# First attention of a hybrid block: scores one step later, four buffers of features and values, the reciprocal at the head of VectorE's next step

### What does this kernel compute?

```python
q = feature_map(x @ Wq.T + bq); k = feature_map(x @ Wk.T + bk)   # elu + 1, 16 heads of 16
v = x @ Wv.T + bv
kv_cum = jnp.cumsum(jnp.einsum('bhtd,bhte->bhtde', k, v), axis=2)
numerator = jnp.einsum('bhtd,bhtde->bhte', q, kv_cum)
denominator = jnp.einsum('bhtd,bhtd->bht', q, jnp.cumsum(k, axis=2))
out = numerator / jnp.maximum(denominator, EPS)[..., None]
x = x + out @ Wo.T + bo
...
logits = layernorm(x) @ router_w.T + router_b     # start of the mixture of experts
```

### Which lines change?

Scores, state and heads of a tile move from lag 2 to lag 3 behind the load, so the pipeline is six steps deep and not five. phi and the values get four buffers each; GpSimd makes qm in a step of its own, after both inverse roots. On TensorE the step becomes: transposes, first half of the scores, query and key projection, value projection, carried state, output projection, logits, second half of the scores, and the rest as before. On VectorE clamp, reciprocal and scaling of the former tile open the step, ahead of the first mask; the additions of y and of the logits follow the second mask. PLACE, the second part of the routing, is done in one step and not two.

```diff
-    LX, LA, LB, LC, LD, LE = 0, 1, 2, 3, 4, 5
+    LX, LA, LM, LB, LC, LD, LE = 0, 1, 2, 3, 4, 5, 6
...
-        phi = B.sb("a_phi", [P, 2, 4, P])
+        phi = B.sb("a_phi", [P, 4, 4, P])
...
-        vz = B.sb("a_vz", [P, 2, 2 * PR, 80])
+        vz = B.sb("a_vz", [P, 4, 2 * PR, 80])
...
+                    if live(LX):
+                        i = it
+
+                        at_least(pool, ln_chain, 3 * i + 3)
+                        pool.tensor_tensor(rstd[:, par:par + 1], mv[:, par, 1:2], core.minus_half[:, :], ALU.pow).then_inc(ln_rstd, 1)
                     if live(LC):
                         i, q = it - LC, (par + LC) % 2
 
                         at_least(pool, x_chain, 4 * i + 4)
                         pool.tensor_tensor(rstd2[:, q:q + 1], mv2[:, q, 1:2], core.minus_half[:, :], ALU.pow).then_inc(r_rstd, 1)
-                    if live(LX):
-                        i = it
-
-                        at_least(pool, ln_chain, 3 * i + 3)
-                        pool.tensor_tensor(rstd[:, par:par + 1], mv[:, par, 1:2], core.minus_half[:, :], ALU.pow).then_inc(ln_rstd, 1)
-                    if live(LA):
-                        i, q = it - LA, (par + LA) % 2
+                    if live(LM):
+                        i, q = it - LM, (par + LM) % 2
 
                         at_least(pool, phi_ready, i + 1)
 
                         at_least(pool, s_psum, 8 * (i - 1))
                         for half in range(2):
-                            ins = pool.tensor_tensor(qm[:, q, half, :, :], phi[:, q, half:half + 1, :].to_broadcast([P, 2, P]),
+                            ins = pool.tensor_tensor(qm[:, q, half, :, :], phi[:, (u - LM) % 4, half:half + 1, :].to_broadcast([P, 2, P]),
                                                      cst[:, C_PARITY:C_PARITY + 2].unsqueeze(2).to_broadcast([P, 2, P]), ALU.mult)
                         ins.then_inc(qm_ready, 1)
...
-                    at_least(pe, s_ready, 2 * min(max(it - LB, 0), NT) if isinstance(it, int) else 2 * (it - LB))
-                    at_least(pe, v_ready, min(it - LA, NT) if isinstance(it, int) else it - LA)
-                    if live(LC):
-                        i, q = it - LC, (par + LC) % 2
-                        at_least(pe, o_ready, i + 1)
-                        at_least(pe, x_chain, 4 * (i - 1) + 1)
-                        for k in range(KD):
-                            ins = pe.matmul(b_y, oT[:, q, k, :], wo[:, k, :], start=(k == 0), stop=(k == KD - 1))
-                        ins.then_inc(y_psum, 1)
-                    if live(LE):
-                        i = it - LE
-                        at_least(pe, xrT_ready, i + 1)
-                        at_least(pe, logits_read, i)
-                        if u == DONE + 2 and live(LE + GT + 1):
-                            routing.count(pe, turn - 1, b_counts)
-                        for k in range(KD):
-                            ins = pe.matmul(b_logits, xrT[:, k, :], rw[:, k, :], start=(k == 0), stop=(k == KD - 1))
-                        ins.then_inc(logits_psum, 1)
+
+                    at_least(pe, s_ready, 2 * min(it - LB, NT))
+                    at_least(pe, x_chain, 4 * min(it - 1 - LC, NT - 1) + 1)
+                    at_least(pe, logits_read, it - LE)
+                    if u == (DONE + 3) % GT and live(LE + GT + 2):
+                        routing.wait_counts_taken(pe, turn - 1 - (DONE + 3) // GT)
                     if live(LB):
                         i, q = it - LB, (par + LB) % 2
                         at_least(pe, qm_ready, i + 1)
-                        scores(i, q, 0)
+                        scores(q, (u - LB) % 4, 0)
                     if live(LA):
                         i, q = it - LA, (par + LA) % 2
                         at_least(pe, turned_ready, it - LA + 1)
...
                                 ins = pe.matmul(b_qk[:, P * g:P * g + P], wqk[:, k, P * g:P * g + P], turned[:, par, 0, k, :],
                                                 start=(k == 0), stop=(k == KD - 1))
                         ins.then_inc(qk_psum, 1)
+                        if live(LB):
+                            at_least(pe, s_ready, 2 * (it - LB) + 1)
+                        at_least(pe, v_ready, i)
+                        for k in range(KD):
+                            ins = pe.matmul(b_v, turned[:, par, 0, k, :], wv[:, k, :], start=(k == 0), stop=(k == KD - 1))
+                        ins.then_inc(v_psum, 1)
                     if live(LB):
                         i, q = it - LB, (par + LB) % 2
 
                         at_least(pe, o_ready, i)
                         at_least(pe, st_ready, i)
                         if (u - LB) % 8 != 0:
-                            carried(u, q)
+                            carried((u - LB) % 4)
 
                         at_least(pe, s_ready, 2 * i + 1)
-                        if live(LC):
-                            at_least(pe, x_chain, 4 * (it - LC) + 1)
-                        if live(LE):
-                            at_least(pe, logits_read, it - LE + 1)
+                        at_least(pe, v_ready, min(it - LA + 1, NT))
+                    if live(LC):
+                        i, q = it - LC, (par + LC) % 2
+                        at_least(pe, o_ready, i + 1)
+                        for k in range(KD):
+                            ins = pe.matmul(b_y, oT[:, q, k, :], wo[:, k, :], start=(k == 0), stop=(k == KD - 1))
+                        ins.then_inc(y_psum, 1)
+                    if live(LE):
+                        i = it - LE
+                        at_least(pe, xrT_ready, i + 1)
                         if u == DONE + 2 and live(LE + GT + 1):
-                            routing.wait_counts_taken(pe, turn - 1)
-                        scores(i, q, 1)
+                            routing.count(pe, turn - 1, b_counts)
+                        for k in range(KD):
+                            ins = pe.matmul(b_logits, xrT[:, k, :], rw[:, k, :], start=(k == 0), stop=(k == KD - 1))
+                        ins.then_inc(logits_psum, 1)
+                    if live(LB):
+                        i, q = it - LB, (par + LB) % 2
+                        scores(q, (u - LB) % 4, 1)
                         heads(u, q, 0)
...
-                    if live(LA):
-                        i, q = it - LA, (par + LA) % 2
-                        if not live(LB):
-                            if live(LC):
-                                at_least(pe, x_chain, 4 * (it - LC) + 1)
-                        at_least(pe, v_ready, i)
-                        for k in range(KD):
-                            ins = pe.matmul(b_v, turned[:, par, 0, k, :], wv[:, k, :], start=(k == 0), stop=(k == KD - 1))
-                        ins.then_inc(v_psum, 1)
...
                 def step(it, u, turn, live):
                     par = u % 2
                     route(0, u, turn, live)
+                    if live(LC):
+                        i, q = it - LC, (par + LC) % 2
+                        dve.wait_ge(o_psum, i + 1)
+                        dve.tensor_scalar(den[:, :], b_o[:, 256:512], DEN_EPS, None, ALU.max).then_inc(o_chain, 1)
+                        dve.wait_ge(o_chain, 2 * i + 1)
+                        dve.reciprocal(rec[:, :], den[:, :]).then_inc(o_chain, 1)
+                        dve.wait_ge(o_chain, 2 * i + 2)
...
+                        at_least(dve, y_psum, i - 1)
+                        dve.tensor_tensor(oT[:, q, :, :].rearrange("p k t -> p (k t)"), b_o[:, 0:256], rec[:, :], ALU.mult).then_inc(o_ready, 1)
+                    route(1, u, turn, live)
                     if live(LB):
                         mask(it - LB, 0)
-                    route(1, u, turn, live)
+                    route(2, u, turn, live)
+                    if live(LX):
+                        if isinstance(it, int) and it in (0, 5):
...
+                            dve.wait_ge(x_here, 16 if it == 0 else 64)
+                        variance(x[:, it, :], stats[:, par, :], mv[:, par, :], ln_chain, 3 * it)
+                    route(3, u, turn, live)
                     if live(LC):
...
+                        i = it - LC
                         dve.tensor_tensor(x[:, i, :], x[:, i, :], bias_o[:, :], ALU.add).then_inc(biased, 1)
...
+                    if live(LA):
+                        i, q = it - LA, (par + LA) % 2
+                        at_least(dve, v_psum, i + 1)
...
+                        at_least(dve, st_psum, i - 3)
+                        at_least(dve, o_psum, i - 3)
+                        dve.tensor_tensor(vz[:, (u - LA) % 4, :, 0:64].rearrange("p a (c e) -> p a c e", c=4)[:, :, 0:4:3, :],
+                                          b_v.rearrange("p (a c e) -> p a c e", a=2 * PR, c=2),
+                                          bias_v[:, :].rearrange("p (a c e) -> p a c e", a=2 * PR, c=2), ALU.add).then_inc(v_ready, 1)
+                    if live(LX):
+                        at_least(dve, ln_rstd, it + 1)
...
```

(102 more changed lines are left out.)

### What does the profiler show before the change?

The page is one execution under the profiler, slowest core; times in us unless marked ns, Lnnn a source line. Parts: engine busy times, 40 slices in busy tenths (PEclk is TensorE's granted clock), DMA queues, the critical chain, the costliest instruction groups (busy, mean ns, idle before and its releaser), DMA issues. The chain is left out here.

```text
span 2177.5 us, 48133 instructions
## 1 busy us (share of the span) xinstructions
PE 1883.8 (87%) x19420; PEld 1677.5 (77%) x19420; DVE 1182.5 (54%) x2980; ACT 775.0 (36%) x1337; POOL 844.5 (39%) x670
## 2 busy tenths in 40 slices
PE   5888888629999999948989988988882899999998
PEld 4666666529999999945866866865762899999998
DVE  4777877725455444515466566566462444455443
ACT  2222222114555444412331332332230544555443
POOL 1212333455555666521101221221303465555564
PEclk9999999959999999977997998998995899999999
DMA  9500010133445544350000000000101444444442
GB/s 367 211 11 22 31 36 32 49 136 90 124 116 131 131 130 108 79 133 30 3 2 20 22 21 20 22 21 20 42 11 49 147 116 107 125 111 131 131 118 25
DMA packets 108536, 175.70 MB, mean 81 GB/s; under 512 B 13777, under 2 KB 89041, under 8 KB 106321
## 3 DMA queue, kind: packets, MB, share of 16 engines
q1 hardware_dynamic: 79184, 135.32, 18.4%
q0 software_dynamic: 29184, 38.03, 9.3%
HBM read 104.31 MB, written 69.01 MB: 80 GB/s over the span
## 5 line engine op out<-in xcount | busy, mean ns | idle before, releaser
L990 ACT ACTIVATE f_e_h<-psum,expert_b 128x640 f32<-128x640 f32 x128 | 101.9, 796 | 226.6 <-PE psum L945 226.6
L990 ACT ACTIVATE g_e_h<-psum,expert_b 128x640 f32<-128x640 f32 x128 | 101.9, 796 | 226.6 <-PE psum L945 226.6
L960 PE MATMUL psum<-g_e_w_high,g_e_hT_low 128*128 128x256 f32 x640 | 179.1, 280 | 0.0
L959 PE MATMUL psum<-g_e_w_low,g_e_hT_high 128*128 128x256 f32 x640 | 179.1, 280 | 0.0
L958 PE MATMUL psum<-g_e_w_high,g_e_hT_high 128*128 128x256 f32 x640 | 179.1, 280 | 0.0
L960 PE MATMUL psum<-f_e_w_high,f_e_hT_low 128*128 128x256 f32 x640 | 179.1, 280 | 0.0
L959 PE MATMUL psum<-f_e_w_low,f_e_hT_high 128*128 128x256 f32 x640 | 179.1, 280 | 0.0
L958 PE MATMUL psum<-f_e_w_high,f_e_hT_high 128*128 128x256 f32 x640 | 179.1, 280 | 0.0
L943 PE MATMUL psum<-g_e_tokT_high,g_e_w_high 128*128 128x320 f32 x512 | 163.4, 319 | 1.5 <-issue 1.5
L943 PE MATMUL psum<-f_e_tokT_high,f_e_w_high 128*128 128x320 f32 x512 | 163.1, 319 | 1.5 <-DVE f_e_tokT_low L1021 1.5
L944 PE MATMUL psum<-g_e_tokT_low,g_e_w_high 128*128 128x320 f32 x512 | 159.4, 311 | 0.0
(11 more groups left out here) (283 smaller groups left out, 5174.9 us busy)
## 6 DMA issues: line engine op xcount, KB each, us to landing
expert_w<-in_w SPq DMA_DIRECT2D x64, 1024.0 KB, 8.1
slots_dram<-a_zero SPq DMA_DIRECT2D x2, 10400.0 KB, 46.2
f_e_tok<-slots_dram SPq DMA_DIRECT2D x16, 650.0 KB, 9.2
g_e_tok<-slots_dram SPq DMA_DIRECT2D x16, 650.0 KB, 9.5
x_tokens_a<-in_x SPq DMA_DIRECT2D x4, 1024.0 KB, 10.7
x_middle<-x_tokens_a SPq DMA_DIRECT2D x8, 512.0 KB, 3.2
x_tokens_b<-x_middle SPq DMA_DIRECT2D x4, 1024.0 KB, 9.8
out<-x_tokens_b SPq DMA_DIRECT2D x8, 512.0 KB, 2.9
```

The costliest lines, as they stand in the source:

```text
L959: pe.matmul(out, high, w2_low[:, v, c, :], start=False, stop=False)
L960: ins = pe.matmul(out, low, w2_high[:, v, c, :], start=False, stop=(c == KF - 1))
L990: act.activation(h[:, c % RING, :].rearrange("p (a b) -> p a b", a=2), psum[:, 2 * (c % 2):2 * (c % 2) + 2, 0:HALF], ACT.Gelu, bias=b1b[:, ...
```

### How long did it take before?

| what | value |
|---|---|
| time, median of three runs | 2181.8 us |
| the profiled execution's own time | 2179.42 us |
| its span | 2177.5 us |
| stretch of the first attention looked at, 40 to 430 us | 390.00 us |
| in it: TensorE busy | 320.78 us |
| in it: VectorE busy | 297.32 us |
| in it: ScalarE, GpSimd busy | 95.19 us, 119.17 us |
| in it: granted TensorE clock | 0.95 |
| query and key projection (L414) of one step, from 200.27 us | 2.05 us |
| the same of the next step, from 213.02 us | 3.09 us |
| first half of the scores of these steps, from 199.63 and 211.86 us | 0.71 us, 1.24 us |

### What was expected?

The prediction took VectorE's pace to bound the first attention: its wait moves, costing 6 us, and extra depth costs about 5 us, against a possible 16 us clock gain (about 2174 us). It forecast slightly slower, 2188 us, range 2168 to 2208.

### Faster or slower?

New time over old: 1.0227, so slower.

After the change the kernel takes 2233.06 us (median of four runs, 2226.43 to 2234.59) against 2182.95 us before; the ratio is 1.0227, 95% interval [1.0202, 1.0253]. That is outside the forecast range of 2168 to 2208 us.

A forecast was written before the change was run, and what follows sets the result against it.

The forecast's parts named there:

- The wait moves and does not shrink: First attention, VectorE: the wait of about 2 us ahead of the first mask goes; one of some 2.2 us arises ahead of the second.
- 0.2 us a step, 6 us in 32 steps: First attention: VectorE's wait ahead of the second mask exceeds the removed one by 0.2 us a step, 6 us in 32 steps.
- The two costs, 6 and 5 us: First attention: 6 us of longer VectorE waits in 32 steps, and about 5 us for the extra step of pipeline depth.
- the faster way, 16 us less: First attention: TensorE's clock stays up, slow steps recover about 0.5 us each; about 2174 us with costs; faster by over 0.3%: 0.22.
- The second loop: First attention: second mask, variance, root, qm, first scores, projection, values, second scores; 11.6 us at higher clock, nearly as long as VectorE's.
- the sum of 11 us: First attention: the costs the forecast counted, 6 us of waits in 32 steps and about 5 us of pipeline depth.
- The clock may fall less often: First attention, TensorE: its pauses are shorter, so its clock may fall less often; if it stays up, 16 us less.
- The extra step of depth, about 5 us: First attention: the pipeline's additional step costs about 5 us.

### Why the prediction had the direction and missed the size

**The main cause.** The change takes no work from VectorE, which sets the step, and in sum no wait either. It replaces the wait ahead of the first mask by one ahead of the second, of the same size, 21.0 us per eight tiles in both kernels, because TensorE now does values, carried state, output projection, logits and scores in a row between the two masks, 4.3 to 4.5 us, in which VectorE has about 2 us of work. On top come waits that did not exist, 9.0 us per eight tiles, and 4.5 us of longer VectorE work: eight tiles take 116.03 us and not 102.60. Of these 13.4 us 10.4 lie in four steps of the eight, those in which VectorE also does the router's small operations and the one behind them, 53.53 us before and 63.88 after: there VectorE's loop jumps back (2.9 us of idle time), and VectorE is busy 3.4 us longer; PLACE's eighteen operations now stand there in one step. How much PLACE alone costs was not tried. Moving the carried state (1.01 us) out of the chain, ahead of the end of the first mask, and a wait for VectorE's reading of the values to behind the logits, brought the kernel from 2233.1 to 2213.0 us, the largest gain of any single edit of the changed kernel. That the chain is a large part is shown by this; the rest of the account is added up from the traces.

**The wait moves and does not shrink: right.** The forecast said a wait of 2.0 us becomes one of 2.2 us. At the higher of TensorE's two clock levels it was 2.08 and became 2.59. The values were entered with 0.75 us of their 1.13, because in their old place the next group overlapped the rest; in the new one the state follows only after 1.06 us (65.27 to 66.33 us of the trace).

**"0.2 us a step, 6 us in 32 steps": the term that failed.** A step without routing at the higher level grew from 11.56 to 12.74 us, and from the first tile's reciprocal to the last one's the attention took 430.6 us and not 387.6: 43 us more where the forecast had 6. Besides 0.5 us of wait, the sum lacked what the new order does to VectorE's neighbours, and it put the end of the turn and PLACE in one step at nothing. The second normalisation follows the variance with only phi (VectorE's features) between them, so it meets GpSimd's inverse root (0.44 us of wait), and then runs beside qm, the query features that GpSimd makes (0.69 us and not 0.41). The root itself took 0.97 us beside phi, where it took 0.55 before beside other work. It fits the contention that the Trainium skill describes in "GPSIMD Engine Reference", section "Key points": GpSimd shares its interfaces to SBUF with VectorE and contends with VectorE instructions that have two SBUF inputs, as phi has, or run in a mode of two ports. The trace agrees for phi and the root, 0.97 against 0.55 us. With qm ahead of the root the second normalisation was back at 0.41 us, and the first one, now beside qm, took 0.71.

**The sum and the forecast.** The two costs, 6 and 5 us, make about 2193 us on top of 2181.8. The forecast stood 5 us below that, at 2188, and the faster way, 16 us less, at 2174 where its terms make 2177; no reason was given, and neither changes the miss.

**The end of the turn: not foreseen.** VectorE's program is a loop over eight tiles. Its jump back costs 2.9 us of idle time; in the old order VectorE waits at that place for the first scores anyway, and no such idle time shows. With the clamp at the head of the step it lies open. With the loop written out this idle time was gone. The Trainium skill says in "Runtime: NRT & Kernel Launch", section "Instruction fetch mechanics", that a taken branch out of the fetched pages waits for the fetch of its target; the idle time without a releaser, at the jump alone, agrees with it. But the kernel took 2230.3 us, hardly less, since the waits for TensorE grew by 4.4 us a turn.

**The second loop, 11.6 us at the higher level and longer at the lower one: named, and not priced.** The forecast named it, qm behind the root on GpSimd, then first scores, projection and values, and said that the slow projection lies on it. It shows in the steps of 13.2 us: TensorE waits 1.7 us for qm, and the projection then often takes up to 3.7 us in place of 2.05. None of this was in the sum of 11 us. The cure that it suggests made things worse: with qm ahead of the root the kernel took 2253.1 us, because the one pause that was left stood ahead of the chain between the masks, and the slow matmuls then fell on it.

**"The clock may fall less often": wrong.** The granted clock went from 0.95 to 0.90 in the stretch of 40 to 430 us. But it does not account for most of the difference. With unread matmuls in the pauses, at 1.00 and 0.97 over a turn, the kernel before took 2181.8 us and the changed one 2236.3 us, as far apart as without them, and 11.2 of the 14.2 us between their turns lie in the four steps with the routing and the jump, where TensorE has idle time left. In the other steps the filling itself sets the pace, so what the clock costs there stays open. The kernel before gained nothing by it either: its ordinary steps were then 12.1 us throughout, in place of 11.6 to 13.2.

**The extra step of depth, about 5 us:** the first reciprocal came 1.9 us later, and from the last one to the first split of weights it took 1.2 us longer, 3.1 us in all.

**What stays open.** With state moved, normalisation moved and the loop written out, 2208.1 us, the kernel is still 26 us above the kernel before. In the profiles 21.9 us of that lie in the first attention and 10.7 us in the Nyström layer, whose code is the same and whose time varied by 12 us between kernels for a reason not found. In a turn of eight tiles VectorE waits only 1.0 us longer than before the change, and is busy 3.75 us longer. Two things that bear on this work were not tried: PLACE in two steps as before, and qm at a time when no normalisation runs.

### What carries over to other kernels?

In a pipeline that goes round in VectorE, a reordering pays only if the round gets shorter: write down, for each wait of the new order, what the other engine must do between the two hand-overs and what VectorE has to do meanwhile, and add every wait, also for small engines. Two loops of nearly the same length can hold each other up: the edit that took 11.2 us from one wait gave 4.7 us of it back to another. Add up the uneven steps too: most of this loss lay in four steps of eight, around the small extra operations and the loop's jump. And look what an old wait was hiding, a loop's jump or a root, before it is moved.

### What was not expected of the hardware?

A pause of TensorE can cost twice where the work behind it is on the critical chain: after one of about 2 us the state's matmuls took 1.84 us and not 1.08 and the output projection 2.00 and not 1.13. Which instructions run at the lower level matters: the kernel with qm ahead of the root had the shorter step at the higher level, 11.95 us against 12.23, and the longest time of all, 2253.1 us. Its granted clock was lower as well, 0.84 against 0.90 from 40 to 430 us, so place and amount are not fully separated.

VectorE's jump back at the end of its loop cost 2.9 us of idle time, with no releaser in the trace.

VectorE and GpSimd lengthened each other beside small work: two operations of 128x16 took 0.47 and 0.58 us on VectorE beside qm, 0.17 each elsewhere, and qm then took 1.73 us, in other steps 1.23.
